# Order of work on four engines between the first feed-forward stage and attention

## What was changed

Only the order of steps changes, on ScalarE, VectorE, GpSimd and the DMA queue of SyncE; TensorE keeps its order and no step is added or removed. GpSimd computes `power(4)` before it prepares the value and output weights of the first pair, and these alternate with `hidden_low(12)` and `hidden_low(13)`; `power(5)` moves ahead of `combine(9)`. VectorE computes `hidden(13)` before `combine(3)`, and one tile (`combine(4)`), not two, before `low(4)`; the keys come before the queries. ScalarE makes `high(4)` one step earlier, the first keys one step earlier and `squares_qk(1)` after the first two units' keys and queries. The load of the next pair's query and key weights goes behind `load_z(7)`.

```diff
--- before.py
+++ after.py
@@ -1332,17 +1332,17 @@
             silu(13)
             normalise(4)
             hidden_high(12)
+            high(4)
             hidden_high(13)
-            high(4)
             silu(14)
-            squares_qk(1)
             silu(15)
             hidden_high(14)
+            keys_of(0)
             hidden_high(15)
-            keys_of(0)
             queries(0)
             queries(1)
             keys_of(1)
+            squares_qk(1)
             exps(0, 0)
             normalise(5)
             exps(0, 1)
@@ -2049,19 +2049,19 @@
             scales(0)
             combine(1)
             combine(2)
+            hidden(13)
             combine(3)
             statistics(4)
-            hidden(13)
             shift(4)
             combine(4)
+            low(4)
+            add_shared(2)
+            hidden(14)
             combine(5)
-            low(4)
-            hidden(14)
-            add_shared(2)
+            keys_of(0)
             hidden(15)
+            queries(0)
             combine(6)
-            queries(0)
-            keys_of(0)
             combine(7)
             statistics(5)
             maxima(0, 0)
@@ -2601,23 +2601,23 @@
             scale_weights(0, 3)
             hidden_low(10)
             hidden_low(11)
+            power(4)
             range_weights(0, 2)
             range_weights(0, 3)
             high_weights(0, 2)
             low_weights(0, 2)
+            hidden_low(12)
             high_weights(0, 3)
             low_weights(0, 3)
-            power(4)
+            hidden_low(13)
+            hidden_low(14)
+            hidden_low(15)
             scale_weights(1, 0)
             scale_weights(1, 1)
-            hidden_low(12)
-            hidden_low(13)
             combine(8)
-            hidden_low(14)
-            hidden_low(15)
+            power(5)
             combine(9)
             combine(10)
-            power(5)
             combine(11)
             combine(12)
             probs_low(0, 0)
@@ -2947,9 +2947,9 @@
             load_z(3)
             load_z(4)
             load_z(5)
-            load_qk(1)
             load_z(6)
             load_z(7)
+            load_qk(1)
             load_z(8)
             load_z(9)
             load_z(10)
```

## The program it belongs to

```python
x = L0_attn_x                                         # (4, 512, 256)
x = x + 0.5 * _L0_ffn_ref(_layernorm(x), ...)         # 64 experts, top 4, capacity 32, and 2 shared experts
x = x + _L0_attn_ref(_layernorm(x), ...)              # 16 heads of 128, weights as codes * scales
x = x + 0.5 * _L0_ffn_ref(_layernorm(x), ...)

# attention
q, k, v = (x @ (w_codes * scales) + b for each)
attn = softmax(q k^T / sqrt(128)); out = attn v
return out @ (wo_codes * wo_scales) + bo
```

## The kernel as it stood

| | |
|---|---|
| median of 3 runs | 998.38 us (996.85 to 998.42) |
| the profiled execution | 998.54 us, its span 996.8 us |
| TensorE busy | 932.2 us, 94% |
| VectorE busy | 764.8 us, 77% |
| ScalarE busy | 647.3 us, 65% |
| GpSimd busy | 646.2 us, 65% |
| chain that ended last | PE 76%, DVE 11%, issue 3%, POOL 2%, DMA 2%, ACT 2% |

### Its profile

One profiled execution on the slowest core, in us unless ns is written; L12 is line 12 of the kernel. 1 busy time (PEld: TensorE's weight loads), 2 busy tenths in 40 slices (PEclk: granted clock), 3 DMA queues, 4 the chain that ended last, 5 costly groups with the idle time before them and its releaser, 6 DMA issues.

```text
span 996.8 us, 18594 instructions
## 1 busy us (share of the span) xinstructions
PE 932.2 (94%) x5812; PEld 567.4 (57%) x5812; DVE 764.8 (77%) x2083; ACT 647.3 (65%) x1426; POOL 646.2 (65%) x613
## 2 busy tenths in 40 slices
PE   8987778899999999999999999999999999987887
PEld 4755456555555555555555555555555556664556
DVE  7952269988888888878888888888888889873247
ACT  6523425988787777877868778777786778533331
POOL 2455558988767768787686866867767556226532
PEclk9987989999999999999999999999999999987999
DMA  8977554477757679697894756747556475476557
GB/s 346 373 223 244 196 183 173 100 138 123 148 98 157 130 149 191 151 207 144 194 203 89 154 106 137 154 92 150 110 128 116 83 119 91 159 248 198 178 185 275
DMA packets 302978, 165.58 MB, mean 166 GB/s; under 512 B 278176, under 2 KB 285600, under 8 KB 300832
## 3 DMA queue, kind: packets, MB, share of 16 engines
q1 hardware_dynamic: 297696, 146.56, 61.7%
q0 software_dynamic: 3072, 9.44, 2.8%
q10 hardware_dynamic: 2112, 8.39, 2.1%
HBM read 68.93 MB, written 28.31 MB: 98 GB/s over the span
## 4 chain that ended last, share of the span: by engine, by line
PE 76%; DVE 11%; issue 3%; POOL 2%; DMA 2%; ACT 2%; another core or an unknown queue 2%; SPq 1%; ACTq 0%; DVEq 0%; POOLq 0%
PE b_o L110 5%; PE b_o L112 5%; PE b_o L111 5%; PE b_p L110 5%; PE b_s L112 5%; PE b_s L111 5%; PE b_s L110 5%; PE b_p L112 5%; PE b_p L111 5%; PE b_out L110 3%; PE b_out L112 3%; PE b_out L111 3%; PE b_v L110 2%; PE b_v L111 2%; PE b_v L112 2%
## 5 line engine op out<-in xcount | busy, mean ns | idle before, releaser
L2474 POOL TENSOR_TENSOR h<-pr,h 128x512 f16<-128x512 f32 x256 | 293.2, 1159 | 157.7 <-ACT h L1180 152.3
L1170 ACT ACTIVATE pr<-b_s,nmax,kappa 128x512 f32<-128x512 f32 x256 | 197.6, 774 | 38.5 <-DVE nmax L1928 35.4
L1925 DVE TENSOR_SCALAR_CACHE_REDUCE junk<-b_s 128x512 bf16<-128x512 f32 x256 | 175.2, 684 | 22.5 <-PE b_s L112 17.5
L1180 ACT ACTIVATE h<-pr 128x512 f16<-128x512 f32 x256 | 153.4, 626 | 2.4 <-DMA pT<-h 1.9
L1956 DVE SCALAR_TENSOR_TENSOR x<-b_out,rinv,x 128x256 f32<-128x256 f32 x256 | 111.4, 476 | 42.2 <-PE b_out L112 40.7
L110 PE MATMUL b_p<-xh,w 128*128 128x512 f16 x256 | 97.0, 379 | 2.7 <-DVE qT L1867 1.9
L110 PE MATMUL b_o<-pT,v 128*128 128x512 f16 x256 | 97.0, 379 | 2.0 <-DVE oT L1944 1.8
L110 PE MATMUL b_s<-kT,qT 128*128 128x512 f16 x256 | 97.0, 379 | 0.0
L111 PE MATMUL b_s<-kT,qT 128*128 128x512 f16 x256 | 97.0, 379 | 0.0
L112 PE MATMUL b_s<-kT,qT 128*128 128x512 f16 x256 | 97.0, 379 | 0.0
L112 PE MATMUL b_o<-pT,v 128*128 128x512 f16 x256 | 97.0, 379 | 0.0
(11 more groups left out here) (226 smaller groups left out, 2261.0 us busy)
## 6 DMA issues: line engine op xcount, KB each, us to landing
raw<-in_experts SPq DMA_DIRECT2D x32, 768.0 KB, 7.5
raw_cs<-in_heads SPq DMA_DIRECT2D x16, 1024.0 KB
zrows<-zero ACTq DMA_DIRECT2D x4, 2048.0 KB, 11.8
z<-zrows SPq DMA_DIRECT2D x16, 512.0 KB, 4.1
zrows<-zero SPq DMA_DIRECT2D x16, 512.0 KB, 3.9
zl<-zrows SPq DMA_DIRECT2D x16, 512.0 KB, 7.5
rows<-xn SPq DMA_DIRECT2D x8, 512.0 KB, 12.0
pT<-h SPq DMA_TRANSPOSE x256, 3.2
```

The source lines that it names most:

```text
L1170: act.activation(pr[n % 4][:], b_s[n % 3][:], ACT.Exp, bias=nmax[:, u % 2, i:i + 1], scale=kappa[:, s:s + 1], accum_out=rsum[:, u % 2, i:i ...
L1180: act.activation(h[n % 4][:, 0, :], pr[n % 4][:], ACT.Copy).then_inc(q["p_high"], 1)
L1925: dve.tensor_scalar(junk[n % 2][:], b_s[n % 3][:], 0.0, None, ALU.add, ALU.max, accum_out=peaks[:, n % 2:n % 2 + 1]).then_inc(q["peak_read ...
L2474: pool.tensor_tensor(h[n % 4][:, 1, :], pr[n % 4][:], h[n % 4][:, 0, :], ALU.subtract).then_inc(q["p_split"], 1)
```

## Expected

TensorE was taken to bound almost the whole kernel, waiting around the change for VectorE and GpSimd chains; its 4 us lead is spent waiting and it ends 0.5 to 1.5 us later: 999.2 us, range 995.6 to 1002.4 us.

## Timing with the edit

The edit hardly moved the run time (+0.46%).

The changed kernel took 1002.08 us (median of ten runs, 1000.42 to 1006.37), the kernel before 997.65 us in ten runs beside it: a ratio of 1.0046, 95% interval 1.0031 to 1.0061. It is slower by about 4.6 us. The profiled execution of the changed kernel took 999.66 us, with a span of 997.9 us, quicker than any of the ten. All ratios compare fast executions alone; the one slow execution of the whole case, 3704.98 us, is one of the six of the first experiment's kernel and is left out there.

The account below looks back on a forecast made before the run.

Parts of the forecast that it names:

- the sum: Whole kernel: TensorE's lead of 4 us is spent waiting, and it goes on 0.5 to 1.5 us later than before.
- slower by over 0.2%: Whole kernel: the outcome class of a time over 0.2% above the kernel before, chance 0.30.
- the likeliest one: Whole kernel: the outcome class of a time within 0.2% of the kernel before, chance 0.43.
- The hole in front of the gate product closes, and TensorE starts the keys 4 to 5 us earlier: TensorE at the gate product: the 3.83 us wait for a hid tile should close; keys start about 4 to 5 us earlier.
- VectorE's combines run 2 to 3 us faster without GpSimd beside them: VectorE's combines 1 to 3: with the weights no longer beside them, 2 to 3 us less up to the statistics.
- GpSimd loses 3 us, gets 2 back from short gaps and spends 1: 2 us late: GpSimd, from power(4) to the second halves of the probabilities: weights end 3 us later; it arrives some 2 us late.
- Some 1.3 us of slack at the first transposed probabilities: TensorE at 191.30: transposed probabilities arrive near 190, so only some 1.3 us of GpSimd's lateness can be absorbed.
- half of the lead survives: Attention: if undisturbed GpSimd work is shorter and late probabilities lose nothing, half of TensorE's lead stays; 996.0 us.

Follow-up runs that it names:

- the first experiment: The changed kernel with GpSimd preparing the value and output weights before power(4) again, all other moves kept: 1007.07 us, ratio 1.0090 to the kernel before.

## Review

### Why the range held and the likeliest time was too low

The forecast was 999.2 us, 1.5 us at most behind the kernel before, in a range of 995.6 to 1002.4 us. The kernel took 1002.08 us, 4.6 us (0.46%) more than before. The direction of the sum was right, and one term was too small by half. The upper bound held by 0.3 us only, and that is in part luck: the sum itself (0.5 to 1.5 us later) was short by at least 3 us, and the outcome fell in the class "slower by over 0.2%", to which the forecast gave 0.30, and not in the likeliest one.

**The main cause.** GpSimd comes to the first probabilities of attention 4.5 us late, and TensorE has to wait for it, 3.97 us at a score product. Counted from ScalarE's silu of shared piece 13, a mark just ahead of the moved steps, GpSimd's first second half of a probability tile starts at 44.40 us, before at 39.92. The lateness is idle time: between `hidden_low(11)` and the first probabilities GpSimd waits 12.2 us, before 6.6 us; from the silu on it was busy for 32.7 of the 44.40 us, before for 32.8 of the 39.92. With 5.5 us of GpSimd's later work left out of the changed kernel (three quarters of the gathered rows, and the scaling, of two combines), the ratio to the kernel before fell from 1.0046 to 0.9990 (0.9967 to 1.0014). In that kernel the 3.97 us wait was gone. The other way, 4.46 us of idle arithmetic given to GpSimd in the kernel before made it slower by a ratio of 1.0085, but there the lateness met TensorE at another place, 5.77 us at the turn of the second chunk. Both tests touch only GpSimd's time there: they show that this time reaches the end, and the first of them also the place. That the same relief would not have sped up the kernel before was not tested.

**"The hole in front of the gate product closes, and TensorE starts the keys 4 to 5 us earlier": right.** The 3.83 us are gone. The keys start 13.4 us behind the silu (at 149.44), before 18.6, so 5.1 us earlier; at the second unit's queries 3.4 us of the lead are left. What took the rest is a new hole of 2.78 us ahead of the first values, which the forecast did not see: they need VectorE's `hidden(15)`, and this now stands behind `combine(5)` and the first keys. Whether `hidden(15)` one or two steps earlier would have kept the lead was not tried.

**"VectorE's combines run 2 to 3 us faster without GpSimd beside them": right.** From the first add of `combine(1)` to the statistics VectorE took 4.9 us (without the hidden tile that now lies between them), before 8.1, so 3.2 us less. The add of `combine(3)` took 0.68 us, before 1.65 us:

```profile
138.43 0.68 DVE L1854 TENSOR_TENSOR z<-z 128x512 f32<-128x512 f32 x1
139.15 0.42 DVE L1856 TENSOR_TENSOR z<-z 128x256 f32<-128x256 f32 x1
139.61 0.48 DVE L1860 SCALAR_TENSOR_TENSOR x<-z,share,x 128x256 f32<-128x256 f32 x1
```

Power(4) came 6.30 us behind the silu, before 8.87, with VectorE's `hidden(13)` ahead of it as well. One reading behind this term was loose: the 0.69 us add of `combine(1)`, taken as undisturbed, ran from 138.70 to 139.39 us, and GpSimd was at its value weights from 138.88 on. Nor was the add at 150.06 us slow (0.68 us), which GpSimd joined at 150.22. In these two cases an add that GpSimd joined after its start was not slowed. The Trainium skill, "SBUF — State Buffer", section "Who interferes with whom", says that a VectorE instruction with both inputs in SBUF contends with a GpSimd instruction that reads SBUF. By that rule the trace agrees: this add has both inputs in SBUF; in the kernel before it began at 144.06 us beside GpSimd's subtraction `wo<-raw_cs,wo` (143.94 to 145.17), and in the changed kernel, at 138.43, GpSimd stood still.

**"GpSimd loses 3 us, gets 2 back from short gaps and spends 1: 2 us late": the mis-sized term.** The 3 us were right: power, weights and one hidden tile between them ended 14.3 us behind the silu, 13.0 without that tile's 1.3 us, against 9.9 us for power and weights before. But the gaps were not given back. Two steps that used to fill them, the scaling of the next pair's weights and `combine(8)`, now stand behind the last hidden tile; GpSimd waited 2.28 us for ScalarE's half of that tile, which ScalarE had late from VectorE (the late `hidden(15)` again), and 1.60 us for the second statistics ahead of power(5). It was 4.48 us late, not 2. How much hangs on what fills the waits was seen when only the weights were put back ahead of power(4): GpSimd then waited 8.1 us for four hidden tiles in a row, its probabilities came another 2.2 us later, and the ratio was 1.0090. With the whole order of GpSimd and the loads put back, and VectorE and ScalarE left as changed, the ratio was 1.0011 (0.9988 to 1.0033), so most of the loss goes with GpSimd's list and the loads; 0.0035 of it by the middle values, though the intervals (1.0031 to 1.0061 against this one) still overlap by 0.0002.

**"Some 1.3 us of slack at the first transposed probabilities": the wrong place to look.** The lateness met TensorE sooner. The exps write into four `pr` tiles, and the fifth exp waits until GpSimd has taken the second half of the first: ScalarE stood 5.26 us, and TensorE 3.97 us at a score product behind it. So the slack to compare with was that of the first second half, not of the fourth. In the kernel before it was some 0.7 us, an estimate: three second halves took 3.39 us from 179.95 on, so the first was done at about 181.1, and the fifth exp began at 181.81.

**The clock, a term that the forecast left out on both sides.** Behind this hole the granted clock was 0.50 from 184 to 186 us and 0.76 from 186 to 188 us, with product pieces of 128x256 at 0.42 us in place of 0.27: this is the half level of 1.2 GHz. Behind the hole of 2.78 us it was 0.56 and 0.59 from 156 to 160 us. The kernel before has one such stretch, behind its hole of 3.83 us (0.62 and 0.53 from 150 to 154 us), which the change took away together with the hole. One stretch became two, and over the whole stretch from the silu to the fixed `b_out` matmul TensorE's busy time rose from 105.3 to 106.6 us with the same work, while its idle time rose from 10.9 to 13.2 us. The Trainium skill, "TensorE: Matmul & The Clock Gate", section "HAM oscillation — how this bites in real kernels", tells that a kernel whose waits bring the clock down starts its next work slowly. By that rule the trace agrees, except that the first 1.0 us or so behind the hole of 3.97 us still ran at full clock.

**The rival "half of the lead survives": false here.** Even with GpSimd relieved, the kernel was only level with the one before, since TensorE then waited 3.74 us at the second turn.

**What stays open.** The profiled pair accounts for 3.6 us in this stretch and has another 1.6 us behind it, without a cause that the traces show; one pair is not enough to divide the 4.6 us of the runs. Whether the new order of VectorE and ScalarE alone costs anything isn't settled either, nor the price of the early power(5): it moved the ratio from 1.0011 to 1.0033 in otherwise equal kernels, with overlapping intervals. The traces of these two show that it exchanges a wait of 3.88 us at the second turn for one of 3.96 us at the score product.

### What to carry to other kernels

An engine that waits soon for something slow should do its work that is ready first; if that work is put behind the wait, it can come back as lateness wherever the engine is next without a pause, here 40 us later (in the kernel before, this one move alone gave a ratio of 1.0079). When a list is reordered, count the engine's idle time from the last common step to the next place that it feeds, and move the steps that fill gaps together: one step put back alone made this kernel worse. Look for the first reuse of a ring of buffers, not the last, when asking how much slack a late engine has. And where the profile names no releaser for a hole, read in the code what the step waits for.

### What the runs showed of the hardware

A hole of 4 us on TensorE cost more than its length: after 3.97 us of waiting the granted clock was at 0.50 for some 3 us, and after a hole of 5.77 us eight 128x128 transposes took 1.97 us, against 1.09 us after one of 2.47 us or of 0.27 us. After 3.88 us they took 1.97 us as well. In the run with only the weights put back ahead of power(4) they took 1.09 us behind a hole of 4.07 us, at the first turn, but the clock fell right behind them (0.60 from 152 to 154 us, 0.55 from 154 to 156 us). So the moment at which it falls differs. The length of the hole doesn't decide alone whether it falls either: a hole of 2.78 us in the changed kernel was followed by 0.56 and 0.59, and one of 2.76 us at the same place, in the kernel with less work on GpSimd, by full clock.

The same program's stages ahead of any change moved by several microseconds from one execution to the next: the silu of piece 13 began at 140.03, 136.00, 138.96, 135.26, 141.06, 140.55, 143.23 and 139.38 us in the eight traces, while the lists of steps up to there differ at most in one small fill. A single pair of profiles can't be compared by its absolute times at this size of effect.
